# Attention scores in plain fp32 on four 32-row tiles of TensorE

**Profiler page.** How to read it: one execution, slowest core, us unless ns; L and a number is a source line. 1 busy time by engine, 2 the same in 40 slices (tenths; PEclk the granted TensorE clock), 3 DMA queues, 4 the chain that set the end, 5 groups by cost and what they waited for, 6 DMA issues and landing times.

```text
span 409.2 us, 7979 instructions
## 1 busy us (share of the span) xinstructions
PE 390.9 (96%) x2716; PEld 355.6 (87%) x2716; DVE 314.4 (77%) x632; ACT 228.6 (56%) x342; POOL 221.7 (54%) x273
## 2 busy tenths in 40 slices
PE   4989879999999999999999999999999999998997
PEld 4778758999889988999889988999889998898887
DVE  3999878597887789687986789687896789745461
ACT  1587266833876357833777346843767346841560
POOL 4679286055940869045950859035950859430740
PEclk9999979999999999999999999999999999999899
DMA  5940202102130021302130021302120021330101
GB/s 172 332 183 13 92 1 66 50 2 104 51 115 0 6 96 51 115 0 103 51 115 0 0 103 51 115 0 103 51 103 13 0 103 51 117 104 1 51 2 51
DMA packets 7742, 28.02 MB, mean 68 GB/s; under 512 B 1648, under 2 KB 3056, under 8 KB 5680
## 3 DMA queue, kind: packets, MB, share of 16 engines
q1 hardware_dynamic: 7728, 27.84, 18.9%
HBM read 23.65 MB, written 4.19 MB: 68 GB/s over the span
## 4 chain that ended last, share of the span: by engine, by line
issue 44%; POOL 26%; PE 19%; DVE 6%; POOLq 1%; DMA 1%; ACT 1%; SPq 1%; DVEq 0%
POOL w_lo L302 13%; POOL xs L290 4%; PE hid_ps L400 3%; PE hid_ps L405 3%; PE hid_ps L408 3%; PE attn_ps L507 3%; POOL rstd L281 3%; POOL xs L326 3%; POOL w_hi L298 3%; PE trans_ps L498 2%; PE score_ps L408 1%; DVE norm L841 1%; DMA xs<-in_x 1%; PE score_ps L400 1%; PE score_ps L405 1%
## 5 line engine op out<-in xcount | busy, mean ns | idle before, releaser
L281 POOL TENSOR_TENSOR rstd<-var_eps,minus_half 128x2 f32<-128x2 f32 x32 | 23.3, 745 | 154.3 <-DVE var_eps L832 154.2
L302 POOL TENSOR_TENSOR w_lo<-w_raw,w_hi 128x512 fp32r<-128x512 f32 x64 | 88.4, 1410 | 0.0
L906 DVE TENSOR_TENSOR hT_lo<-hid,hT_hi 128x512 fp32r<-128x512 f32 x64 | 61.1, 977 | 15.5 <-ACT hT_hi L729 15.3
L400 PE MATMUL hid_ps<-w_hi,hT_hi 128*128 128x256 f32 x240 | 71.3, 297 | 0.0
L408 PE MATMUL hid_ps<-w_hi,hT_lo 128*128 128x256 f32 x240 | 68.4, 285 | 0.0
L405 PE MATMUL hid_ps<-w_lo,hT_hi 128*128 128x256 f32 x240 | 68.3, 285 | 0.0
L721 ACT ACTIVATE hid<-hid_ps,b_sb 128x512 f32<-128x512 f32 x64 | 44.1, 689 | 34.4 <-DVE hT_lo L906 18.3
L507 PE MATMUL attn_ps<-vals,probT 128*128 128x96 f32 x512 | 60.4, 274 | 0.0
L507 PEld LDWEIGHTS attn_ps<-vals,probT 128*128 128x128 f32 x512 | 59.1, 192 | 0.0
L400 PE MATMUL hid_ps<-fT_hi,w_hi 128*128 128x512 f32 x128 | 52.8, 413 | 0.9 <-ACT fT_hi L715 0.7
L704 ACT ACTIVATE probT<-trans_ps 128x512 f32<-128x512 f32 x64 | 34.8, 595 | 28.3 <-PE trans_ps L498 27.7
(11 more groups left out here) (128 smaller groups left out, 823.9 us busy)
## 6 DMA issues: line engine op xcount, KB each, us to landing
w_raw<-in_w SPq DMA_DIRECT2D x16, 1024.0 KB, 4.8
out<-xs SPq DMA_DIRECT2D x7, 512.0 KB, 2.6
xs<-in_x SPq DMA_DIRECT2D x1, 3072.0 KB, 15.3
xs<-in_x SPq DMA_DIRECT2D x2, 512.0 KB, 5.2
b_sb<-in_b SPq DMA_DIRECT2D x8, 128.0 KB, 4.7
out<-xs SPq DMA_DIRECT2D x1, 384.0 KB, 2.3
probT<-in_ctx SPq DMA_DIRECT2D x1, 256.0 KB, 3.8
prob<-in_wk SPq DMA_DIRECT2D x1, 256.0 KB, 4.4
```

The source lines that it names most:

```text
L302: last = gp.tensor_tensor(lo[:, part], w_raw[:, part], hi[:, part].bitcast(F32), ALU.subtract)
L400: mm(o, w_hi, m_hi, start=start, stop=False)
L906: v.tensor_tensor(hT_lo[:, f, :], hid[:, f % 2, :], hT_hi[:, f, :].bitcast(F32), ALU.subtract).then_inc(h_ready, 1)
```

**Old kernel.**

| what | before |
|---|---|
| time, median of two runs | 409.69 us (408.04 and 411.34) |
| span of the profiled execution | 409.2 us |
| TensorE matmuls busy | 390.9 us, 96% |
| VectorE busy | 314.4 us, 77% |
| ScalarE busy | 228.6 us, 56% |
| GpSimd busy | 221.7 us, 54% |
| HBM traffic | 68 GB/s over the span |

**Computes.**

```python
B, S, D, H, HD = 4, 1024, 256, 16, 16
q = split_heads(layernorm(x) @ Wq + bq)
k = split_heads(ctx @ Wk + bk)
v = split_heads(ctx @ Wv + bv)
scores = einsum('bhqd,bhkd->bhqk', q, k) / sqrt(HD)
scores = where(mask == 0, -1e9, scores)
out = einsum('bhqk,bhkd->bhqd', softmax(scores), v)
x = x + tanh(g_xattn[0]) * (merge_heads(out) @ Wo + bo)
h = gelu(layernorm(x) @ w1[e].T + b1[e])
x = x + tanh(g_ffn[0]) * (h @ w2[e].T + b2[e])
```

**Modification.** The queries are kept once, in plain fp32, and the keys once, each 32-row strip of a chunk holding one pair of heads with the other head's rows zeroed. A score block is eight plain fp32 products with 32 rows of contraction and 128 columns; the four strips of a chunk address four row tiles of the array and write four PSUM banks: both `score_ps` and both `attn_ps` banks (for one block ahead of the loop `trans_ps` and `hid_ps`). Each block signals once, at its end. The weighted values of tiles 0 and 1 now wait for the last subtraction of the group. The order of the work in the loop is changed in places. The value projection ahead of the loop moves from the `attn_ps` to the `hid_ps` banks.

```diff
-        qT = sb("qT", [P, C * 2, TOK], F32R)
-        oT_hi, oT_lo = qT[:, 0:C, :], qT[:, C:2 * C, :]
+        qT = sb("qT", [P, C, TOK])
+        oT_hi = sb("oT_hi", [P, C, TOK], F32R)
+        oT_lo = sb("oT_lo", [P, C, TOK], F32R)
...
-        keys_hi = sb("keys_hi", [P, B, C, HG, K], F32R)
-        keys_lo = sb("keys_lo", [P, B, C, HG, K], F32R)
+        keys = sb("keys", [P, B, C, 2, K])
...
+        score_two = stack.enter_context(nc.psum_tensor("score_ps", [P, 2, TOK], F32))
+        trans_two = stack.enter_context(nc.psum_tensor("trans_ps", [P, 2, TOK], F32))
+        hid_two = stack.enter_context(nc.psum_tensor("hid_ps", [P, 2, TOK], F32))
+        attn_two = stack.enter_context(nc.psum_tensor("attn_ps", [P, 2, TOK], F32))
+        score_ps, trans_ps, hid_ps, attn_ps = ([two[:, i, :] for i in range(2)] for two in (score_two, trans_two, hid_two, attn_two))
+        loop_banks, early_banks = (score_two, attn_two), (trans_two, hid_two)
...
-        def half_rows(side):
-            return slice(side * P // 2, (side + 1) * P // 2)
-
-
-        def keys_hi_part(half, h):
-            two = slice(half * 2, half * 2 + 2)
-            return (keys_hi[:, two, :, h, :], kT_hi[h // (HG // 2)][:, :, two, :].bitcast(F32).rearrange("p c b k -> p b c k"),
-                    twin_of[:, h % (HG // 2):h % (HG // 2) + 1])
-
-        def keys_lo_part(half, h):
-            two = slice(half * 2, half * 2 + 2)
-            return (keys_lo[:, two, :, h, :], kT_lo[:, :, two, :].bitcast(F32).rearrange("p c b k -> p b c k"),
-                    head_of[:, h:h + 1])
+        def keys_part(side):
+            return (keys[:, :, :, side, :], kT.rearrange("p c b k -> p b c k"), parity[:, side:side + 1])
+
+        def place(pair):
+            return pair % JJ * C + pair // JJ
...
-            pool.wait_ge(kT_hi_ready, 4)
-            alone(pool)
-            for h in range(POOL_HI_HEAD, HG):
-                last = gp.tensor_scalar(*keys_hi_part(0, h), 0.0, ALU.mult, ALU.add)
-            last.then_inc(keys_hi_ready, 1)
-            pool.wait_ge(kT_lo_ready, 1)
-            alone(pool)
-            for h in range(POOL_LO_HEAD, HG):
-                last = gp.tensor_scalar(*keys_lo_part(0, h), 0.0, ALU.mult, ALU.add)
-            last.then_inc(keys_lo_ready, 1)
-            for h in range(HG):
-                last = gp.tensor_scalar(*keys_lo_part(1, h), 0.0, ALU.mult, ALU.add)
-            last.then_inc(keys_lo_ready, 1)
+            pool.wait_ge(kT_ready, 1)
+            gp.tensor_scalar(*keys_part(1), 0.0, ALU.mult, ALU.add).then_inc(keys_ready, 1)
...
-            def scores(g, t, bank=score_ps, before=1):
-
+            def scores(g, t, banks=loop_banks, before=1):
+
+                if t >= before:
+                    pe.wait_ge(shifted, g * (B * C) + (t - before) * C + C)
+                if t == 0:
+                    pe.wait_ge(q_ready, g * C + C)
                 for c in range(C):
-                    if t >= before:
-                        pe.wait_ge(shifted, g * (B * C) + (t - before) * C + c + 1)
-                    if t == 0:
-                        pe.wait_ge(q_ready, g * (C * 2) + c * 2 + 2)
-                    for side in range(2):
-
-                        heads = slice(side * HG // 2, (side + 1) * HG // 2)
-                        o = bank[c][:, side * TOK // 2:(side + 1) * TOK // 2]
-                        q = qT[:, c * 2 + side, t * P:(t + 1) * P]
-                        mm(o, q, keys_hi[:, t, c, heads, :].rearrange("p h k -> p (h k)"), start=True, stop=False)
-                        last = mm(o, q, keys_lo[:, t, c, heads, :].rearrange("p h k -> p (h k)"), start=False, stop=True)
-                    last.then_inc(s_ps_ready, 1)
+                    for jj in range(JJ):
+
+                        rows = slice(jj * 2 * HD, (jj + 1) * 2 * HD)
+                        last = mm(banks[jj // 2][:, jj % 2, c * P:(c + 1) * P], qT[rows, c, t * P:(t + 1) * P],
+                                  keys[rows, t, c, :, :].rearrange("p a k -> p (a k)"), start=True, stop=True)
+                last.then_inc(s_ps_ready, 1)
 
...
             def weighted_values(g, t):
                 pe.wait_ge(pT_ready, g * (B * C) + t * C + C)
+                if t < 2:
+                    pe.wait_ge(shifted, g * (B * C) + B * C)
                 if t >= 2:
                     pe.wait_ge(o_ready, g * B + t - 1)
                 for j in range(PAIRS):
-                    last = mm(attn_ps[t % 2][:, j * PW:j * PW + PVN], probT[:, t % 2, j, :], vals[:, t, j * PW:j * PW + PVN],
+                    last = mm(attn_ps[t % 2][:, j * PW:j * PW + PVN], probT[:, t % 2, place(j), :], vals[:, t, j * PW:j * PW + PVN],
...
             queries(0, False)
             values_product(0)
-            pe.wait_ge(keys_hi_ready, 2)
-            pe.wait_ge(keys_lo_ready, 2)
-            scores(0, 0, score_ps, 2)
-            scores(0, 1, hid_ps, 2)
             values_product(1)
-            pe.wait_ge(keys_hi_ready, 3)
-            pe.wait_ge(keys_lo_ready, 3)
-            scores(0, 2, score_ps, 2)
+            pe.wait_ge(keys_ready, 2)
+            scores(0, 0, loop_banks, 2)
+            pe.wait_ge(vals_scaled, 2)
+            scores(0, 1, early_banks, 2)
+            scores(0, 2, loop_banks, 2)
+            pe.wait_ge(shifted, 2 * C)
             prob_transposed(0, 0)
-            scores(0, 3, hid_ps, 2)
+            scores(0, 3, loop_banks, 1)
             prob_transposed(0, 1)
...
             def iteration(e, g, more):
-                for f in range(3):
+                for f in range(2):
                     hidden(e, f)
                 scores(g, 0)
-                for f in range(3, 5):
+                for f in range(2, 5):
                     hidden(e, f)
                 scores(g, 1)
                 for f in range(5, FC):
@@ -612,25 +593,25 @@
                 ffn_out(e, 0, 0, 6)
                 ffn_out(e, 1, 0, 2)
                 ffn_out(e, 0, 6, FC)
-                ffn_out(e, 1, 2, 4)
                 prob_transposed(g, 0)
-                ffn_out(e, 1, 4, 5)
+                ffn_out(e, 1, 2, 5)
                 prob_transposed(g, 1)
+                scores(g, 3)
+                ffn_out(e, 1, 5, FC)
+                ffn_out(e, 2, 0, 1)
                 weighted_values(g, 0)
-                scores(g, 3)
                 prob_transposed(g, 2)
                 weighted_values(g, 1)
                 weighted_values(g, 2)
                 prob_transposed(g, 3)
-                ffn_out(e, 1, 5, FC)
+                ffn_out(e, 2, 1, 3)
                 weighted_values(g, 3)
-                ffn_out(e, 2, 0, 2)
+                ffn_out(e, 2, 3, 6)
                 o_transposed(g)
-                ffn_out(e, 2, 2, 5)
                 if more:
                     x_transposed(g + 1)
                 out_projection(g)
-                ffn_out(e, 2, 5, FC)
+                ffn_out(e, 2, 6, FC)
...
-            def q_hi(g):
+            def q_out(g):
                 for c in range(C):
                     act.wait_ge(q_ps_ready, g * C + c + 1)
-                    for side in range(2):
-                        rows = half_rows(side)
-                        activation(qT[rows, c * 2 + side, :], score_ps[c][rows, :], ACT.Identity,
-                                   bias=bq_sb[rows, c:c + 1]).then_inc(q_hi_ready, 1)
+                    activation(qT[:, c, :], score_ps[c][:, :], ACT.Identity, bias=bq_sb[:, c:c + 1]).then_inc(q_ready, 1)
...
-            def q_lo(g, parts):
-                for part in parts:
-                    c, side = part // 2, part % 2
-                    dve.wait_ge(q_hi_ready, g * (C * 2) + part + 1)
-                    rows = half_rows(side)
-                    v.scalar_tensor_tensor(qT[half_rows(1 - side), part, :], score_ps[c][rows, :],
-                                           bq_sb[rows, c:c + 1], qT[rows, part, :].bitcast(F32),
-                                           ALU.add, ALU.subtract).then_inc(q_ready, 1)
...
-            def maxima(g, t, bank=score_ps):
-
-                for c in range(C):
-                    dve.wait_ge(s_ps_ready, g * (B * C) + t * C + c + 1)
-                    v.tensor_reduce(smax[:, t % 2, c * HG:(c + 1) * HG],
-                                    bank[c][:, :].rearrange("p (h k) -> p h k", k=K), AX_X, ALU.max).then_inc(max_done, 1)
-
-            def shift(g, t, bank=score_ps):
+            def maxima(g, t, banks=loop_banks):
+
+                dve.wait_ge(s_ps_ready, g * B + t + 1)
+                for n in range(2):
+                    v.tensor_reduce(smax[:, t % 2, n * PAIRS:(n + 1) * PAIRS].rearrange("p (i h) -> p i h", i=2),
+                                    banks[n][:, :, 0:D].rearrange("p i (h k) -> p i h k", k=K), AX_X, ALU.max).then_inc(max_done, 1)
+
+            def shift(g, t, banks=loop_banks):
 
                 if t >= 2:
                     dve.wait_ge(pT_ps_ready, g * (B * C) + (t - 1) * C)
-                for c in range(C):
```

(90 more changed lines are left out.)

**Forecast.** TensorE was taken to bound the main loop. From 409.7 us, +3 (score blocks), +8 (new wait) and -3 (before the loop) gave about 417 us, range 402 to 440 us.

**After the run.** The kernel now needs 6.0% more time.

The changed kernel takes 434.66 us (434.62 and 434.70) against 409.69 us. The ratio is 1.060, with a 95% interval of 1.050 to 1.071: 25 us slower. The time lies inside the stated range of 402 to 440 us and on the forecast side, but the forecast of 417 us had less than a third of the loss.

A forecast was written before the change was run, and what follows sets the result against it.

The forecast's parts named there:

- the upper end of 440 us: Score block: if all passes run in sequence it takes 2.0 us, 28 us more in all, kernel near 440 us.
- the three terms of the sum: Score block +3 us, new wait of the weighted values' banks +8 us, low parts of queries ahead of the loop -3 us.
- TensorE bounds the loop, so its time and its waiting count in full: Main loop: matmuls busy 46.27 of 46.40 us a pass; TensorE changes count seven times, VectorE and ScalarE savings count nothing.
- Two row tiles overlap at a time, 0.86 us, and 0.3 us for the change of shape: +3 us: Score block: 1.03 us before, then 0.86 us plus some 0.3 us; 0.12 us more for each of 28 blocks.
- The weighted values wait for the fourth block, 1.2 us a pass, +8 us: Loop: handoffs and VectorE's maximum and subtraction take 2.7 us, twelve FFN matmuls cover 1.5; 1.2 us remain, seven times.
- the low end of the range, 402 us: Score block: both passes of all four tiles overlap, 0.43 us, saving 11 us in all; with a shorter stall 402 us.
- Ahead of the loop the low parts go, -3 us: Before the loop: the queries' low parts, four in a row at 0.74 us each, and the split keys go, -3 us.

**Why the prediction was right in direction and too small in size.**

The prediction forecast slower, 417 us in a range of 402 to 440 us. The time was 434.66 us. That it lies inside the range is partly luck: the upper end of 440 us was worked out for a score block of 2.0 us with all its passes one after the other, and the block took 0.66 us. Of the three terms of the sum one was right where it stands and two had the wrong sign, and the largest loss was in none of them. The main cause of the loss is not the plain fp32 products. It is what was put around them: four PSUM banks for each score block tie the scores to the weighted values, and the order of the work was rearranged for it. The kernel before, given only that order, the wait of the weighted values and the handshake per whole block, with its fp32r scores kept, took 438.55 us instead of 409.89 us.

- **"TensorE bounds the loop, so its time and its waiting count in full": right for the kernel before, too simple for what the change makes of it.** A pass grew from 46.4 to 49.3 us, and of the 49 us of a window 2.3 had no matmul, where a pass before had 0.13. The 22 and 18 us of work that left VectorE and ScalarE did not keep it from growing. But once TensorE waits, added time hides in the waits: with the score products of the changed kernel issued twice TensorE had 1.8 us more to do in a pass, and the pass grew by 0.9 us.
- **"Two row tiles overlap at a time, 0.86 us, and 0.3 us for the change of shape: +3 us": wrong in how many tiles overlap, and so in sign.** The prediction let the second pass of one product overlap the first of the next, eight steps in all. The trace shows four clusters of four entries: all four tiles side by side, the two passes of a product still one after the other, 0.66 us to the next instruction against 0.95 to 1.17 us. With 0.09 us ahead of the block and 0.11 us behind it, where nothing waits, it costs 0.86 us, less than the old one. Issuing the eight products twice added 0.45 us a block, and 6.3 us in all. This full overlap was in the prediction only as the way to the low end of the range, 402 us. It came, and the kernel was slower all the same: against the old kernel with order, wait and handshake, the rest of the change gained 4 us.
- **"The weighted values wait for the fourth block, 1.2 us a pass, +8 us": right in mechanism and size where it stands, wrong as a sum.** From the end of the fourth block to the weighted values 2.67 us go by, where the prediction had 2.7 us, and the FFN matmuls in between need 1.44, so 1.2 us. But added to the old kernel on top of the new order the wait cost only 0.3 us a pass in the loop, as it shares a chain with a later wait, ahead of the transposes of `attn`, where the time shrank from 1.88 to 1.20 us.
- **The order of the work: left out of the sum, and the largest single term.** The change lets the fourth score block come ahead of the first weighted values and moves FFN products and a normalisation to make room. With this order alone the kernel before took 425.4 us, 15.5 us more, 2.2 to 2.5 us in each pass: 1.1 us ahead of the transposes of `attn`, 0.7 us in the out projection, 0.35 us in the last transposes. The first is traced to a cause: VectorE reaches the four scalings that give `norm` later, GpSimd starts to subtract for `w_lo` earlier, and where they meet the scalings take 4.44 us instead of 2.37. In the changed kernel they take 3.58 us; with the scalings called ahead of two normalisations they took 2.32 us and the kernel 430.9 us instead of 434.7. For the out projection the traces show that the nine FFN matmuls which covered the copies of its input now stand ahead of the transposes instead of behind them; no run isolates that 0.7 us.
- **The handshake per whole block: left out too.** The kernel before with the new order and the wait took 431.7 us, and 438.6 us when each score block also waited for all its banks and was handed over whole, 1.1 us a pass. In the changed kernel the third block waits 0.47 us for all its banks.
- **"Ahead of the loop the low parts go, -3 us": wrong in sign.** They are gone, and the very first score block starts 0.6 us earlier (23.48 against 24.06 us), but the first weighted values start 3.7 us later and the first score block of the loop 2.4 us later (65.68 against 63.30 us). Some 1 us of that may be chance: the kernel that had only the order in the loop changed had it at 64.38 us. In the first group TensorE now waits time and again for VectorE to free its banks, with nothing beside it to do:

```profile
26.81 0.38 PE L467 MATMUL score_ps<-keys,qT 32*128 32x128 f32 x2 [1.50 <-DVE prob L834]
...
29.20 1.97 PE L478 MATMUL trans_ps<-ident,prob 128*128 128x128 f32 x8 [1.65 <-DVE prob L834]
32.55 0.58 PE L467 MATMUL score_ps<-keys,qT 32*128 32x128 f32 x2 [1.38 <-DVE prob L834]
...
37.16 3.70 PE L489 MATMUL attn_ps<-vals,probT 128*128 128x96 f32 x16 [1.47 <-DVE prob L834]
```

  and before, where the three waits of TensorE in this stretch were 0.76 to 0.97 us:

```profile
33.47 1.92 PE L507 MATMUL attn_ps<-vals,probT 128*128 128x96 f32 x16
```

  Its granted clock falls, too. Windows of the changed kernel:

```profile
24.00:28.00 4.00, 1.67 (x40) 1.09 (x35) 3.73 (x7) 1.79 (x4) 3.59 (x7) 0.93 0.20 76
28.00:32.00 4.00, 1.97 (x8) 1.57 (x8) 3.13 (x6) 2.25 (x3) 4.00 (x4) 0.50 0.00 0
32.00:36.00 4.00, 3.13 (x24) 2.51 (x24) 2.06 (x4) 0.87 (x2) 1.29 (x2) 0.50 0.31 106
36.00:40.00 4.00, 2.84 (x13) 2.87 (x14) 1.01 (x2) 1.27 (x2) 0.00 (x0) 0.50 0.37 158
```

  and of the kernel before:

```profile
24.00:28.00 4.00, 3.18 (x21) 2.90 (x22) 3.79 (x6) 3.28 (x9) 2.92 (x5) 1.00 0.24 93
28.00:32.00 4.00, 3.73 (x29) 3.43 (x27) 4.00 (x8) 3.24 (x5) 2.23 (x5) 1.00 0.00 2
```

  Matmuls were busy for 1.67 of 4 us, then the clock stood at 0.50, which is 1.2 GHz, for all of the next 12 us; before, 3.18 of 4 us and the full 2.4 GHz. The first sixteen entries of the weighted values took 3.70 us instead of 1.92. How the time divides between the waits and the clock was not tested by a run of its own.

**What to carry to other kernels.**

A change that makes one operation cheaper on a full engine is to be priced with the banks and the order that it asks for: here the score blocks gained 1.5 us a pass and what surrounds them lost 4.4. When calls are moved to make room, look at what each other engine now runs at the same moment, as two engines that were apart before can meet. Put the surroundings of a change on the old kernel first; with its old products it gave the loss, and more.

**What the runs showed of the hardware that was not expected.**

- A plain fp32 product with 32 rows and 128 columns has two entries, and with four row tiles that write four banks four products run side by side: four clusters of four entries, 0.11 us apart. Twice the products cost 0.45 us a block, 0.056 us for each product of two passes, where 16 passes on the whole array took 1.71 us.
- VectorE's scaling of 128x256 from SBUF to SBUF took 0.40 us alone, 0.70 us beside GpSimd's one-input copy (0.71 us on average), and 1.36 us beside its two-input subtraction (1.42 us on average). The Trainium skill, in "SBUF — State Buffer", Who interferes with whom, states that VectorE and GpSimd share one pair of SBUF ports under an exclusive lock, which operations such as `tensor_scalar` can take, and that the second to come is blocked until the first is through. The trace agrees: the time of a scaling goes with the length of GpSimd's instruction.
- A wait put into a chain that already waits cost about a third of its length: 0.8 us at the FFN output products, 0.3 us in the pass.
